# Projections in items of 128 rows, transfers issued by SyncE, and parameters loaded ahead in a language-model tower on one core

## The chip, the cores and the metric

One core of a Trainium2 chip runs the whole program in one launch. The metric is the device time of one execution in microseconds. A core has TensorE (PE), whose weight loads stand in the trace as PEld, VectorE (DVE), ScalarE (ACT), GpSimd (POOL), SyncE (SP), and 16 DMA engines that all queues share. A transfer is issued by an engine's queue (SPq, ACTq, POOLq in the trace), and that engine does nothing else for the time of the issue.

## The reference, cut to what matters

The input is 4 sequences of 512 token numbers (2048 tokens). Everything behind the embedding is C = 192 wide, in float32.

```python
def tower(x):
    x = tok_embed[x]                                  # 768 wide
    x = gelu(x @ W1.T + b1) @ W2.T + b2               # 192 wide
    x = x + mixture_attention(layer_norm(x))
    x = x + attention(layer_norm(x, ln1), causal=True)      # 12 heads of 16
    x = x + moe(layer_norm(x, ln2), experts=8, top=2)
    x = x + differential_attention(layer_norm(x))           # 24 sub-heads of 8
    x = x + gated_moe(rms_norm(x, scale), experts=16, top=4)

def mixture_attention(x):                             # 12 heads of 16
    q, k, v = x @ Wqkv + bqkv
    z = (k[..., None] - mean) / exp(0.5 * logvar)     # 192 components for each of 192 channels
    k = logsumexp(-0.5 * z**2 - 0.5 * logvar - 0.5 * log(2 pi) + log_softmax(mix_coef), axis=-1)
    return softmax(q @ k.T) / sqrt(192) @ v @ Wproj + bproj

def differential_attention(x):
    lam = exp(sum(lq1 * lk1)) - exp(sum(lq2 * lk2)) + 0.2
    a = softmax(q @ k.T / sqrt(8))                    # two maps a head
    y = (a[:, 0] - lam * a[:, 1]) @ v
    return rms_norm(y) * subln * 0.8 @ Wo + bo
```

The sketch leaves out details of the residual paths and of the experts, which the change does not touch.

## The kernel before, in words

The function `tower` writes sixteen stages one after the other; nearly every stage is one or more blocks, and a block ends for all engines together, with a barrier. A wait at the end of SP's part of a block therefore holds the whole program. Tokens lie as 16 tiles of 128 (`NT`), four to a sequence; `h` [128, 16, 192] is the running activation in SBUF.

`embed` (L114): SP loads ids and four parameters, GpSimd gathers rows of 768 for each tile, TensorE transposes them, VectorE copies them, and two products with a gelu on ScalarE between them follow, sequence by sequence.

`normalise` (L239) runs before each sublayer: VectorE combines statistics, ScalarE takes a root, VectorE scales in four quarters (in the second sublayer GpSimd adds the shift, L326), and TensorE turns the result into channel-major `xT`. The gain and the shift are loaded by SP at its start (L267, L269) and VectorE waits for them ahead of the quarters.

`project_qkv` (L353, three calls with tags p0, p1 and p2): SP loads the weights (L397). Queries and keys are made channel-major in items: an item is one half of 192 rows (96) for one batch of 512 tokens, so 8 items for the queries and 8 for the keys. For the mixture (p0) only the queries go this way; its keys, six items that stay in SBUF, and everywhere 16 items of values follow. Each q or k item is two matmuls (L445) of 96 x 512, ScalarE's bias (L507), in p2 a clamp (L486), a bf16 cast (L491), what is left (L493), a second cast by ScalarE (L518), and the last rest by VectorE (L461). So a float32 row becomes three bf16 pieces. SP sends them to DRAM (L404): three copies of a query item, three of a key item in p1, five in p2. The ring between these steps has four places (`R`).

`mixture_tables` (L521) loads three tables in seven transfers and computes scale, offset and weight columns; `mixture_keys` (L573) then sweeps 3 blocks of 8 groups of 12 pairs of components over 192 x 2048 keys. A pair (128 x 2048 words) is squared by ScalarE (L673) or, twice a group, by GpSimd (L768, L772), VectorE takes minima (L728), GpSimd or VectorE subtracts (L787, L734), ScalarE takes the exponential (L679, L683), and TensorE adds it up (L810) in a ring of 20 pairs: 16 buffers of its own (`OWN`) and four lent by `h` and the values, which SP has spilled to DRAM before. After each group the old sum is scaled by GpSimd's drop (L783), ScalarE's exponential (L701), VectorE (L752) and TensorE (L815).

`attend` (L856, tags a0, a1, a2): SP loads chunks of queries and keys, twelve transfers each (L973), four chunks ahead. A unit is a group of four heads of a batch (12 units in a0 and a1, 24 in a2). TensorE first makes scores of all tiles (L1043) from which VectorE takes maxima (L1183); GpSimd splits these in pieces (L1012 ff.), TensorE turns them (L1092), ScalarE copies the rows (L1138) and its queue writes them beside the queries (L1131), so that the second scores (L1064) come out with the maximum taken off. ScalarE takes exponentials (L1125), TensorE weighs the values (L1080). The contexts are copied (L1169), their sums moved by four transfers of ScalarE's queue (L1147), inverted, split, sent back in three more per batch (L1157) and multiplied in. All this is one hand-written order in steps `g`, in which each engine does its part of step `g` for all of these jobs; the distance between maxima and second scores is `LAG` = 14 slots.

`attention_lambda` (L1212) computes the scalar lambda in a block of its own, `head_rms` (L1244) is the differential attention's norm, `project_out` (L1330) loads its weights (L1344, L1347), adds bias and residual in one VectorE operation (L1357) and then does 16 tiles of three matmuls (L1376) with two PSUM slots, which VectorE adds up (L1362).

## Time and profile before

| | us |
|---|---|
| median of the runs | 3147.59 |
| runs, lowest and highest | 3145.33, 3152.56 |
| the profiled execution | 3155.17 |
| its span | 3153.4 |
| mean granted clock of TensorE | 0.896 |
| PE, DVE, ACT, POOL busy | 2596.3, 2152.7, 1801.4, 1575.5 |

The span is that from the first to the last instruction of the profiled execution. Of the stages, the mixture keys are the longest (1196 us), then the gated experts (463), the third attention (387), the first experts (303), and the two other attentions (203 and 182). In a profile's row the times are a start and a duration, or for a group of instructions the sum of the busy time and the mean of one in ns; what stands in brackets, or behind the last bar, is idle time of the engine just ahead, with who ended it.

### The profile page before, as it was taken

Reading aid. Unit: us, or ns where it says so; the run is one execution under the profiler, and the core shown is the slowest. Engines: PE = TensorE matmul, PEld = TensorE weight load, DVE = VectorE, ACT = ScalarE, POOL = GpSimd, SP = SyncE. Lnnn points to the kernel's source line nnn. Section 1 sums busy time; section 2 is a strip of 40 time slices with the busy share of each in tenths; the row PEclk is TensorE's granted clock in tenths of the full one; section 3 lists DMA queues with packets and bytes.
Section 4 is the critical chain, followed back from the end, with each engine's and each line's share of the span. In section 5 each row is a group of like instructions: output and inputs, shape, how many; then the busy total and the mean of one; then the engine's idle time right before and its main releaser. Section 6 shows DMA issues by size and latency. Waiting matters only on the chain. (4 is left out here: it accounts for less than half of the span.)

```text
span 3153.4 us, 36985 instructions
## 1 busy us (share of the span) xinstructions
PE 2596.3 (82%) x11736; PEld 1420.9 (45%) x11737; DVE 2152.7 (68%) x2846; ACT 1801.4 (57%) x2246; POOL 1575.5 (50%) x980
## 2 busy tenths in 40 slices
PE   7649999999998999878668856995699996469996
PEld 4323333333433333312334455992222222369996
DVE  2599999999999999367466533115777744666665
ACT  0399999999999999546334511222276660012221
POOL 2179999999999999500010002541001111036664
PEclk9779999999999999979877967996699986579997
DMA  2320000000000000142023124662422100259984
GB/s 91 113 71 0 0 1 0 10 1 0 0 1 10 0 1 0 41 96 58 5 78 75 44 87 108 153 126 78 111 48 48 33 3 4 82 132 199 200 198 123
DMA packets 111044, 191.58 MB, mean 61 GB/s; under 512 B 29514, under 2 KB 84616, under 8 KB 108800
## 3 DMA queue, kind: packets, MB, share of 16 engines
q1 hardware_dynamic: 81108, 159.20, 18.9%
q0 software_dynamic: 24320, 27.78, 5.0%
q10 hardware_dynamic: 5484, 2.96, 0.4%
q8 instruction: 68, 1.11, 0.2%
q14 instruction: 64, 0.52, 0.1%
HBM read 147.79 MB, written 43.45 MB: 61 GB/s over the span
## 5 line engine op out<-in xcount | busy, mean ns | idle before, releaser
L810 PE MATMUL mk_total<-mk_buf,ident 128*128 128x512 f32 x1856 | 823.1, 599 | 119.7 <-ACT mk_buf L679 90.7
L810 PEld LDWEIGHTS mk_total<-mk_buf,ident 128*128 128x128 f32 x1856 | 348.0, 191 | 589.6 <-issue 381.9
L787 POOL TENSOR_TENSOR mk_buf<-mk_buf,mk_neg_max 128x2048 f32<-128x2048 f32 x135 | 612.3, 4560 | 0.0
L728 DVE SCALAR_TENSOR_TENSOR mk_lowest<-mk_buf,tab,mk_lowest 128x1024 f32<-128x1024 f32 x425 | 546.7, 1286 | 46.0 <-ACT mk_buf L673 12.1
L1183 DVE TENSOR_REDUCE a_top<-a_slot 128x2 f32<-128x1024 f32 (+3 forms) x384 | 419.8, 1121 | 148.7 <-PE a_slot L1043 101.4
L1125 ACT ACTIVATE a_pt<-a_score 128x512 f32<-128x512 f32 (+3 forms) x768 | 374.8, 563 | 185.0 <-PE a_ctx L1080 67.8
L673 ACT ACTIVATE mk_buf<-keys,tab 128x1024 f32<-128x1024 f32 x388 | 458.2, 1234 | 1.9 <-PEq L537 1.9
L1770 PE MATMUL m_e_hid<-m_e_xrT,m_e_w 96*128 96x128 f32 (+1 forms) x2880 | 348.8, 278 | 0.0
L1770 PEld LDWEIGHTS m_e_hid<-m_e_xrT,m_e_w 96*128 96x128 f32 (+1 forms) x2880 | 337.5, 193 | 6.9 <-issue 3.2
L683 ACT ACTIVATE mk_buf<-mk_buf,tab 128x1024 f32<-128x1024 f32 x270 | 294.5, 1142 | 9.0 <-POOL mk_buf L787 9.0
L1043 PE MATMUL a_slot<-a_ks,a_qs 72*128 72x512 bf16 (+4 forms) x768 | 243.1, 394 | 60.8 <-DMA a_ks<-k_pieces 42.9
L1064 PE MATMUL a_score<-a_qs,a_ks 75*128 75x512 bf16 (+4 forms) x768 | 247.4, 381 | 32.6 <-ACT a_pt L1125 30.4
L1012 POOL CAST a_top_all<-a_top 128x16 bf16<-128x16 f32 x48 | 9.4, 196 | 529.4 <-PE a_score L1064 325.4
L1736 POOL DMA_INDIRECT m_sums<-m_e_y,m_put x120 | 190.3, 1586 | 142.0 <-ACT m_e_y L1868 129.4
L734 DVE SCALAR_TENSOR_TENSOR mk_buf<-mk_buf,tab,mk_snap 128x1024 f32<-128x1024 f32 x194 | 239.0, 1275 | 0.7
L1080 PE MATMUL a_ctx<-a_pt,vals 128*32 128x512 f32 (+3 forms) x1536 | 202.6, 600 | 18.9 <-ACT a_pt L1125 10.1
L1814 DVE TENSOR_TENSOR m_e_picked<-m_e_xr,m_hot 128x16 f32<-128x16 f32 (+1 forms) x120 | 20.7, 173 | 283.2 <-PE m_e_xt_ps L1755 283.2
L1856 ACT ACTIVATE m_e_gate<-m_e_glu 128x384 f32<-128x384 f32 x80 | 41.8, 523 | 257.9 <-DVE m_e_glu L1828 257.9
L679 ACT ACTIVATE mk_buf<-mk_buf 128x2048 f32<-128x2048 f32 x97 | 184.6, 1903 | 5.3 <-DVE mk_buf L734 5.3
L1779 PE MATMUL m_e_y_ps<-m_w,m_e_act_sb 128*128 x960 | 176.5, 327 | 2.3 <-DVE m_e_act_sb L1838 1.4
L1043 PEld LDWEIGHTS a_slot<-a_ks,a_qs 96*128 96x128 bf16 (+1 forms) x768 | 66.0, 102 | 223.9 <-issue 141.3
L1727 POOL DMA_INDIRECT m_e_xr<-m_x_rows,m_get x120 | 118.3, 985 | 90.1 <-DVE m_e_xrT L1816 87.8
(329 smaller groups left out, 3707.4 us busy)
## 6 DMA issues: line engine op xcount, KB each, us to landing
m_e_w<-in_moe_w SPq DMA_DIRECT2D x120, 576.0 KB
a_ks<-k_pieces SPq DMA_DIRECT2D x144, 64.0 KB, 2.7
a_qs<-q_pieces SPq DMA_DIRECT2D x132, 64.0 KB, 2.7
q_pieces<-p_piece SPq DMA_DIRECT2D x72, 96.0 KB, 1.9
a_ks<-k_pieces SPq DMA_DIRECT2D x36, 192.0 KB
a_qs<-q_pieces SPq DMA_DIRECT2D x33, 192.0 KB
m_sums<-mk_scaled SPq DMA_DIRECT2D x16, 384.0 KB, 4.8
k_pieces<-p_piece SPq DMA_DIRECT2D x64, 96.0 KB, 1.9
```

Of the source, the lines that this page charges most:

```text
L673: nc.scalar.activation(pair(q)[:, u, :], keys[:, q // (C // 2), :], ACT.Square, scale=column(0, q, u), bias=column(1, q, u)).then_inc(squa ...
L683: nc.scalar.activation(pair(q)[:, u, :], pair(q)[:, u, :], ACT.Exp, scale=-1.0, bias=column(2, q, u)).then_inc(exped, 1)
L728: nc.vector.scalar_tensor_tensor(out=out, in0=pair(q)[:, j % 2, :], scalar=column(2, q, j % 2), in1=lowest[:] if j else snap[:], op0=ALU.s ...
L734: nc.vector.scalar_tensor_tensor(out=pair(q)[:, u, :], in0=pair(q)[:, u, :], scalar=column(2, q, u), in1=snap[:], op0=ALU.subtract, op1=AL ...
L787: nc.gpsimd.tensor_tensor(pair(q), pair(q), neg_max[:, (n - 1) % 2, :].unsqueeze(1).to_broadcast([P, 2, W]), ALU.subtract).then_inc(off_po ...
L810: mm = nc.tensor.matmul(total[n % 2][:, w:w + 512], k["ident"][:], pair(q)[:, u, w:w + 512], start=p == 0 and u == 0, stop=False)
L1043: mm = nc.tensor.matmul(slot[n % 2][:, a, 0:k_to(qt)], qs[0:K0, j % R, hh * S + qt * P:hh * S + (qt + 1) * P], ks[0:K0, j % R, hh * S:hh * ...
L1064: mm = nc.tensor.matmul(score[e % 3][:, lo:S], ks[0:K0 + 3, j % R, hh * S + kt * P:hh * S + (kt + 1) * P], qs[0:K0 + 3, j % R, hh * S + lo ...
L1080: mm = nc.tensor.matmul(ctx[VP * l:VP * l + VP, lo:S], vals[:, b * TPB + kt, (4 * c + l) * VP:(4 * c + l + 1) * VP], pt[:, unit % PT, l, l ...
L1125: nc.scalar.activation(pt[:, unit % PT, l, lo:S], score[e % 3][:, lo:S], ACT.Exp, scale=scale)\
L1183: nc.vector.tensor_reduce(top[:, t % 2, qt, l:l + 2], slot[n % 2][:, :, 0:k_to(qt)], axis=AX.X, op=ALU.max).then_inc(slot_free[n % 2], 1)
L1770: mm = nc.tensor.matmul(hid[par][:, o, f * P:(f + 1) * P], w1[0:rows, r, c, o * FH + f * P:o * FH + (f + 1) * P], xrT[0:rows, par, c, :], ...
```

## The change

Five things change.

1. Parameters lie in tiles that live for the whole program (`k["par"]`). SP loads those of the first projection during `embed`, and during each `attend`, behind the loads of the first four chunks, the ones that come next (`ahead`: 11, 11 and 10 transfers). The waits for them inside `normalise`, `project_qkv`, `project_out` and `head_rms` are gone; instead SP waits for them at the end of its block.
2. The tables and the lambda are computed in `embed`. ScalarE's queue issues the seven table loads; SP the four vectors of lambda.
3. In `project_qkv` an item has 128 rows. Queries and keys of one batch are 384 rows, so three items (the middle one is 64 rows of queries and 64 of keys); in the mixture two batches of queries are three items. The number of sends is the same (24, 48, 64), as an item with two kinds of rows is sent in two parts.
4. In `attend` the rows, the sums and the reciprocals are sent by SP, in its own order of steps, and the loads of a later chunk are spread over the steps of the units.
5. `project_out` lets GpSimd add the base in four quarters and has four PSUM slots. `mixture_keys` has 15 own pair buffers instead of 16, of 19 in all, and ScalarE and GpSimd wait for the spill at the first use of a lent one.

```diff
-def embed(nc, k, sem, d, h):
+def embed(nc, k, sem, d, h, tab, neg_lambda, ahead):
...
+                for to, source in ahead:
+                    sp.dma_start(to, source).then_inc(ahead_in, 16)
+                sp.wait_ge(ahead_in, 16 * len(ahead))
...
             def _(act_):
+                act_.dma_start(mix[:], d["mix_coef"].partition_broadcast(P)).then_inc(table_in, 16)
...
+                act_.wait_ge(top_ready, 1)
+                nc.scalar.activation(emix[:], mix[:], ACT.Exp, bias=neg_top[:], accum_out=esum[:]).then_inc(exp_ready, 1)
...
             def _(dve):
...
+                dve.wait_ge(table_in, 16 * 7)
...
+                    if b == 0:
+                        finish_tables()
...
-                loads = [(wq[:], d["Wq"]), (wk[:], d["Wk"]), (wv[:], d["Wv"]), (bq[:], d["bq"]), (bk[:], d["bk"]),
-                         (bv[:], d["bv"].partition_broadcast(P))]
...
-                    for i in range(copies[what]):
-
-                        sp.wait_ge((hi_ready, mid_ready, lo_ready)[i % 3], n + 1)
-                        first = i * hd + c * hd // 2
...
+                    for i in range(3):
+
+                        sp.wait_ge((hi_ready, mid_ready, lo_ready)[i], n + 1)
+                        for lo, hi, to, first, batch in rows_of(what, c, b):
+                            for copy in range(i, to.shape[1] // hd, 3):
+                                rows = to[batch, copy * hd:(copy + 1) * hd, :, :].rearrange("d c (h s) -> (d c h) s", s=S)
+                                sp.dma_start(rows[first:first + hi - lo, :], piece[i][lo:hi, n % R, :]).then_inc(pieces_out[n % R], 16)
...
-    OWN = 16
+    OWN = 15
     RING = OWN + 4
-    LENT = 8
+    LENT = 3
...
+    def loads_at(g):
+
+        span = SLOTS * subs
+        j, i = divmod(g - LAG - 1, span)
+        j += R - 1
+        count = 2 * len(runs)
+        return [(j, n) for n in range(count) if n * span // count == i] if R <= j < CHUNKS else []
...
+                for to, source in ahead:
+                    sp.dma_start(to, source).then_inc(ahead_in, 16)
+                for g in range(G):
+                    if g and rows_at(g - 1) is not None:
+                        t = rows_at(g - 1)
+                        sp.wait_ge(taken, score_at["rows", t] + 1)
...
+                        sp.dma_start(heads_of[:, :, t % subs, :], top_rows[:]).then_inc(rows_in, 16)
+                    if g and copy_at(g - 1) is not None:
...
+                        sp.wait_ge(ctx_copied, t + 1)
...
+                    if unfold_at(g) is not None:
...
+                        sp.wait_ge(recip_split, 4 * b + 4)
...
+                    for j, i in loads_at(g):
+                        if i == 0:
+
+                            sp.wait_ge(scored, score_at["exp", subs * (j - R + 1) - 1, SLOTS - 1, 1] + 1)
+                        dst, src = list(blocks(j))[i]
+                        sp.dma_start(dst, src).then_inc(loaded[j % R], 16)
+                sp.wait_ge(ahead_in, 16 * len(ahead))
...
-                    if g and rows_at(g - 1) is not None:
-                        t = rows_at(g - 1)
-                        act.wait_ge(taken, score_at["rows", t] + 1)
...
             def _(pool):
-                nc.gpsimd.memset(wo[:], 0.0).then_inc(cleared, 1)
+                for q in range(4):
+                    part = slice(q * QT, (q + 1) * QT)
+                    nc.gpsimd.tensor_tensor(base[:, part, :], resid[:, part, :], bo[:].unsqueeze(1).to_broadcast([P, QT, C]), ALU.add)\
+                        .then_inc(based, 1)
```

## Rows read from the trace of the kernel before

**Rows 1.** Busy time by window: window, length, five engines, clock, DMA share, GB/s
```profile
141.60:153.60 12.00, 0.00 (x0) 0.00 (x0) 2.01 (x7) 3.82 (x6) 0.00 (x0) 0.54 0.32 104
153.60:1349.60 1196.00, 1056.73 (x2400) 449.86 (x2400) 1079.50 (x870) 1143.99 (x969) 1120.23 (x395) 0.98 0.03 12
...
1650.60:1832.50 181.90, 145.81 (x1212) 70.39 (x1212) 95.01 (x112) 85.20 (x217) 18.31 (x69) 0.84 0.23 55
...
2159.60:2167.10 7.50, 0.00 (x0) 0.00 (x0) 0.66 (x4) 1.49 (x2) 0.00 (x0) 0.50 0.04 3
```

**Rows 2.** Groups by line: busy us, mean ns, then idle before and its ender
```profile
L445 PE MATMUL p_slot<-xT,p_wq 96*96 96x512 f32 x32 | 17.1, 702 | 6.5 <-DMA p_bkp<-in_mix_bk_packed 6.5
L445 PE MATMUL p_slot<-x1nT,p_wq 96*96 96x512 f32 x32 | 17.0, 699 | 7.1 <-DMA p_bv<-in_ffn_bv 7.1
L445 PE MATMUL p_slot<-x3T,p_wq 96*96 96x512 f32 x32 | 16.3, 675 | 6.6 <-DMA p_bv<-in_diff_bv 6.6
L445 PE MATMUL p_slot<-x1nT,p_wk 96*96 96x512 f32 x32 | 13.9, 593 | 0.0
```

**Rows 3.** Busy time by window, start of the first projection's matmuls
```profile
102.00:109.00 7.00, 6.91 (x9) 2.54 (x10) 1.11 (x2) 0.77 (x2) 0.18 (x1) 0.54 0.05 14
```

**Rows 4.** Timeline of VectorE in the third projection: start, duration, instruction
```profile
2189.11 0.42 DVE L486 TENSOR_SCALAR p_x<-p_x 96x512 f32<-96x512 f32 x1 [0.56 <-ACT p_x L507]
...
2191.24 0.42 DVE L486 TENSOR_SCALAR p_x<-p_x 96x512 f32<-96x512 f32 x1
```

**Rows 5.** Timeline of SP's queue in the third projection
```profile
2206.51 20.07 SPq L404 DMA_DIRECT2D k_pieces<-p_piece  x40
```

**Rows 6.** Mixture keys: timelines of GpSimd and TensorE, then a group of ScalarE
```profile
1227.11 2.37 POOL L783 TENSOR_TENSOR mk_drop<-mk_neg_max 128x1024 f32<-128x1024 f32 x1 [1.04 <-DVE mk_neg_max L728]
...
1238.48 2.37 POOL L768 TENSOR_SCALAR mk_buf<-keys,tab 128x1024 f32<-128x1024 f32 x2
...
1274.27 2.37 POOL L783 TENSOR_TENSOR mk_drop<-mk_neg_max 128x1024 f32<-128x1024 f32 x1 [1.05 <-DVE mk_neg_max L728]
1276.60 31.57 POOL L787 TENSOR_TENSOR mk_buf<-mk_buf,mk_neg_max 128x2048 f32<-128x2048 f32 x7
...
1240.45 1.88 PE L815 MATMUL mk_total<-mk_scaled,ident 128*128 128x512 f32 x4
...
1257.45 3.60 PE L810 MATMUL mk_total<-vals,ident 128*128 128x512 f32 x8
...
L683 ACT ACTIVATE mk_buf<-mk_buf,tab 128x1024 f32<-128x1024 f32 x270 | 294.5, 1142 | 9.0 <-POOL mk_buf L787 9.0
```

**Rows 7.** A transfer group of ScalarE's queue, and TensorE's groups in the attentions
```profile
1447.35 1.82 ACTq L1147 DMA_DIRECT2D a_sums<-a_ctx_sb  x3
...
L1064 PE MATMUL a_score<-a_qs,a_ks 75*128 75x512 bf16 (+4 forms) x768 | 247.4, 381 | 32.6 <-ACT a_pt L1125 30.4 <-DMA a_qs<-a_top_rows 1.4 <-ACT a_top_rows L1138 0.2
...
L1080 PE MATMUL a_ctx<-a_pt,vals 128*32 128x512 f32 (+3 forms) x1536 | 202.6, 600 | 18.9 <-ACT a_pt L1125 10.1
```

**Rows 8.** Queues of SP and ScalarE at the starts of two attentions
```profile
1370.98 0.42 SPq L973 DMA_DIRECT2D a_ks<-k_pieces  x1
1371.25 1.37 ACTq L1131 DMA_DIRECT2D a_qs<-a_top_rows  x1
...
1669.69 0.78 ACTq L1131 DMA_DIRECT2D a_qs<-a_top_rows  x1
...
1672.24 0.42 SPq L973 DMA_DIRECT2D a_ks<-k_pieces  x1
```

**Rows 9.** Groups of the output projections and of the normalisations
```profile
L1376 PE MATMUL o_slot<-o_wo,yT 128*128 128x192 f32 x288 | 55.6, 363 | 16.5 <-DMA o_wo<-in_mix_Wo 5.9 <-DMA o_wo<-in_ffn_Wo 5.7 <-DMA o_wo<-in_diff_Wo 4.9
...
L326 POOL TENSOR_TENSOR x1n<-x1n,n_shift_bc 128x768 f32<-128x768 f32 x4 | 7.3, 1835 | 37.6 <-DVE x1n L315 37.6
...
L296 DVE SCALAR_TENSOR_TENSOR m_x<-x,n_mv,n_gain_bc 128x192 f32<-128x192 f32 x16 | 5.6, 414 | 2.6 <-DMA n_shift_bc<-in_ffn_ln_b 2.6
```

**Rows 10.** Busy time by window in the second attention
```profile
1726.00:1733.00 7.00, 7.00 (x41) 3.80 (x41) 3.63 (x5) 2.90 (x7) 0.00 (x0) 0.50 0.00 0
```

393 lines of the change are left out of this document (177 added, 216 removed).

## The prediction, made before the changed kernel was seen

> **What bounds the kernel now.** I read the table of the sixteen stages first [rows 1], because blocks end for all engines together: a stage that shrinks moves everything behind it, and a stage's bound is its own. Then, stage by stage, I read the groups of instructions for the idle time in front of the first matrix work, and last the timelines around those gaps. The whole profiled execution took 3155.2 us (span 3153.4), 7.6 us above the median of the three runs, 3147.6; the sum is made against 3155.2 and carried over to the median.
>
> The longest stage, the mixture keys, is 1196 us in which ScalarE (1144 us) and VectorE (1080 us) and GpSimd (1120 us) are all nearly full [rows 1]. Its work goes in 24 rounds of twelve pairs. From one drop step of GpSimd to the next it is 1274.27 - 1227.11 = 47.16 us, and there GpSimd waits 1.04 or 1.05 us for VectorE each time; ScalarE's exponentials waited for GpSimd 9.0 us in the whole stage [rows 6]. So the pace is ScalarE's, with GpSimd a little over 1 us behind it. The change takes no work from any of them, so 38% of the time can't get shorter. What it touches is the seams: two small blocks that do nothing but load and compute tables (12.0 and 7.5 us [rows 1]), the starts of the three projections, where TensorE waits 6.5, 7.1 and 6.6 us for parameters [rows 2], those of the three output projections (5.9, 5.7 and 4.9 us [rows 9]), and ScalarE's queue in the attentions, which issues transfers between exponentials.
>
> **Tables and lambda.** The two blocks vanish: -12.0 and -7.5, together -19.5 [rows 1]. Their work goes into the embedding. There ScalarE gets the 3.8 us that it did in the table block and VectorE its 2.0 us [rows 1], both in front of the first batch, where they wait for gathered rows anyway; the seven table transfers are issued by ScalarE's queue, at its start idle. If the gathers hide it all it costs 0; if none of the ScalarE time is hidden, and two new fills of GpSimd come on top, about 5. I take +2.5. Cover gone (a table landing late behind the gathers), it is those 5 and the lateness.
>
> **Projections.** Parameters now are resident. The three waits [rows 2] are 20.2 us; about 1 us each is the change of block, which stays: -17.2. Also TensorE's clock: after that idle stretch the first matmuls of the first projection ran at a granted clock of 0.54 [rows 3], that is at the lower of its two levels, and the query matmuls took 702 ns against 593 ns for the key ones of the second projection [rows 2]. Over 32 of them that is 3.5 us. Where the engine was busy at the end of the normalisation before (first and third), I take back 3.2 and 2.5 of it; in the second nothing. Ends: 0 and -10.5 for three; taken -5.7.
>
> Items: each item is 512 columns on one piece of rows, and VectorE's chain per item is the bound. In the third projection it repeats every 2191.24 - 2189.11 = 2.13 us, of which the guard is 0.42 [rows 4]; so 1.71 us without guard, as in the other two. An operation on 128 rows costs what one on 96 does, since it's the columns that set its time (all of these operate on 512). Items fall from 8 to 6, 16 to 12, 16 to 12: -2 x 1.71 = -3.4, -4 x 1.71 = -6.8, -4 x 2.13 = -8.5. But the number of sends stays at 24, 48 and 64, all by SP: 40 of them took 20.07 us, 0.50 each [rows 5]. Forty-eight are 24 us against 12 x 1.71 = 20.5 of VectorE; 64 are 32 us against 12 x 2.13 = 25.6. So the sends become late; behind them lie some 16 value items that need no send, which cover most of it in the second projection (+0.5) but not in the third (+2). Sum of the items -18.7 + 2.5 = -16.2.
>
> The page "DMA: Bandwidth & Descriptors" of the Trainium skill (rules for kernel authors) advises against two transfers to disjoint halves of the partitions, which share the same engines; the item that holds query rows below and key rows above is sent just so. By that rule those sends would bring nothing over one send. The trace has every send at 0.50 us of the queue [rows 5], whatever its rows, and the count of sends is the same before and after, so nothing of the sum hangs on it.
>
> **Mixture keys.** The ring falls from 20 to 19 slots. A squares step of GpSimd then has to wait for one pair more to be summed. At 1238.48 GpSimd would begin its squares while TensorE is still to do the sums that start at 1240.45 [rows 6]: 2.0 us later; the next squares about 1 us later. GpSimd has 1.04 us to spare in each round, and ScalarE, which sets the pace, hardly ever waits for its results: 9.0 us over 270 exponentials, against 24 rounds [rows 6]. So I take it that the pace stays and only the tail, where GpSimd subtracts seven times in 31.57 us [rows 6], begins some 2 us later. With a little for the finishing groups +3, between 0 and +6. Cover gone, see the last rival.
>
> **Attentions.** Per unit (12, 12 and 24 units) ScalarE's queue now gives out the rows transfer and four sums transfers; three of these last 1.82 us together [rows 7], and no exponential starts meanwhile. All waits of TensorE for exponentials in the three attentions are 30.4 us at the scores and 10.1 us at the contexts [rows 7]: 40.5 us bound the gain. I take about three quarters of them, 0.6 a unit: 48 x 0.6 = -29. The reciprocals' three transfers, like the sums, 9 times inside the attentions, -0.7 each: -6; 29 + 6 stays below the 40.5. At the ends of the blocks the last transfers are issued 1 us quicker in each: -3.
>
> The other side: SP must issue its first loads and then the 10 or 11 parameter transfers before the first rows transfer. In the first attention SP's loads end at 1371.4 and ScalarE's queue issued the rows at 1371.25; in the second they end at 1672.66 and the rows were issued at 1669.69 [rows 8]. An issue lasts 0.42 us [rows 8] and the sends followed each other at 0.50 [rows 5]; with 11 at 0.46 that is 5.1 us more: rows at 1376.5 and 1677.8, so +5.2 and +8.1. I take +12 for the two, nearly all of it, since TensorE's order is fixed and the scores stand in front of later maxima; the ends are 0 and +13. In the third a first chunk serves two units, so that the maxima of the first take longer against the same loads, and I put 0, at worst the +8.1 of the second. Nobody else is behind SP there than the later loads. In the steady state SP issues 17 transfers a unit, 17 x 0.46 = 7.8 us, and the second attention, the shortest, has 181.9 / 12 = 15.2 us a unit on average [rows 1]. That fits, but half of a chunk's loads come behind the rows transfer. Sum of the attentions: -29 - 6 - 3 + 12 = -26.
>
> The same page of the Trainium skill (issuing engines are not separate DMA queues) states that the engine which issues saves only the time on its own sequencer. That time is just what the trace shows lost on ScalarE, 1.82 us for three [rows 7]. By the rule alone, with SP's time worth as much, the move would be worth 0 and the whole would end 26 us later; that is the first rival.
>
> **Output projections and normalisations.** TensorE's waits for the output weights are 5.9 + 5.7 + 4.9 = 16.5 us [rows 9]; 1.5 us each are the block change and pipeline fill: -12. The base is now added by GpSimd in four parts, of which one like it (128x768) lasts 1.84 us [rows 9]; the first hides behind the first four tiles, now that there are four slots, so 0, and 2 us a stage if not. Waits for the affine parameters: -2.6 [rows 9] in the second normalisation of the block, in the two others, where more work precedes the first use, about 1 each: -4.6.
>
> **Sum.** -19.5 + 2.5 - 17.2 - 5.7 - 16.2 + 3 - 26 - 12 - 4.6 = -95.7. 3155.2 - 95.7 = 3059.5 for an execution like the profiled one, and 3147.6 - 95.7 = 3051.9 for the median: **3052 us**. What can be told from no change is about 0.2%, 6.3 us.
>
> **Rivals.**
> 1. SP's queue takes back what ScalarE's gives. For it: rows, sums and half the loads now stand in one order on one queue, and a wait for a sum holds up loads behind it. Against: 7.8 of 15.2 us. If the whole of the 26 us is lost: 3078, and with the loads of the second attention late as well up to 3090.
> 2. More gain than summed: spells at the lower clock disappear. From 1726 to 1733 TensorE was busy all 7.0 us at 0.50 [rows 10], behind a stop of ScalarE's queue; at the upper level the same is 3.5 us. Some four such spells: -10 to -20, 3037.
> 3. The fewer items don't shorten the projections, as the unchanged 24, 48 and 64 sends bound them: the 16.2 are lost and 2 more, 3070.
> 4. Slower: the ring of 19 stops ScalarE. If both squares steps of GpSimd in a round wait for a whole pair's sums (eight matmuls, 3.60 us from 1257.45 on [rows 6]) and that is passed on, a round grows by 2 x 3.60 - 1.04 = 6.2 us; over 24 rounds +148, about 3200. It decides from 95.7 / 24 = 4.0 us a round. Against it: ScalarE's 9.0 us of waits in 270 exponentials; a pair's subtraction is done well ahead of its exponential. For it: the stage has 24 rounds, so that each us a round costs 24.
>
> **Chances.** Forecast, by itself 3037 to 3067: 0.58. Rival 1: 0.14. Rival 2: 0.16. Rival 3: 0.07. Rival 4: 0.03; something unnamed 0.02. The range of 3022 to 3092 takes in the first three rivals and the bounds of the costs. Faster by over 0.2%: 0.95; within: 0.02; slower: 0.03, the last rival.
>
> **What would show it.** Right: no table and no lambda block; query matmuls starting within 1.5 us of each projection's block; VectorE's pace per item unchanged at 1.7 and 2.1 us with 12 items; TensorE's waits for exponentials under 10 us in all; the first scores of the first two attentions 4 to 8 us later behind the maxima; a round of the mixture keys still 47.2 us. Wrong: rounds of over 48 us; sends of SP that the ring of pieces waits for; score matmuls that wait for chunks or rows inside the attentions.

## The result and the profile after

The changed kernel takes 3095.8 us (median of four runs, 3094.4 to 3100.8) against 3149.7 us of the kernel before in the same runs: a ratio of 0.983, with a 95% interval of 0.9815 to 0.985, so 1.7% faster. 3052 had been forecast, and 3022 to 3092 as the range, so the time lies just above it. The profiled execution took 3100.8 us, the slowest of the four, and 54.4 less than the one of before; of the 96 us forecast 54 came.

The page of the profile says little of this by itself. The stages do, whose lengths I read from the start of each stage's first instruction in the two traces:

| stage | before | after | change | forecast |
|---|---|---|---|---|
| tables and lambda | 19.5 | 0 | -19.5 | -19.5 |
| constants, embedding, first normalisation | 96.2 | 101.9 | +5.7 | +2.5 |
| first projection | 45.2 | 33.8 | -11.4 | -12.1 |
| mixture keys | 1196.0 | 1208.4 | +12.4 | +3 |
| second projection | 49.3 | 42.7 | -6.6 | -12.4 |
| third projection | 56.9 | 49.7 | -7.2 | -14.6 |
| first attention | 203.0 | 207.3 | +4.3 | |
| second attention | 182.0 | 189.8 | +7.8 | |
| third attention | 387.4 | 365.8 | -21.6 | |
| the three attentions | 772.4 | 762.9 | -9.5 | -26 |
| output projections | 73.2 | 60.6 | -12.6 | -12 |
| later normalisations, with their loads | 59.4 | 54.6 | -4.8 | -4.6 |

The windows over five of the stages, in the columns of [rows 1]:

```profile
135.90:1344.30 1208.40, 1062.45 (x2400) 450.84 (x2400) 1079.62 (x870) 1144.76 (x969) 1119.92 (x395) 0.97 0.04 12
1344.30:1551.60 207.30, 166.51 (x828) 45.26 (x828) 131.85 (x116) 115.11 (x217) 18.33 (x69) 0.85 0.23 53
...
1594.60:1637.30 42.70, 37.35 (x112) 23.16 (x112) 26.12 (x52) 14.97 (x24) 5.81 (x2) 0.85 0.38 111
1637.30:1827.10 189.80, 141.28 (x1212) 70.37 (x1212) 95.50 (x112) 85.68 (x217) 18.32 (x69) 0.84 0.25 58
...
2206.60:2572.40 365.80, 313.80 (x1656) 91.01 (x1656) 259.05 (x224) 228.78 (x433) 44.73 (x130) 0.90 0.17 43
```

Against [rows 1] VectorE, ScalarE and GpSimd are busy as long in the mixture keys as before, within 0.8 us, and TensorE, which is not full there, 5.7 us longer; yet the stage is 12.4 us longer: that is waiting, not work. In the second attention TensorE is even busy 4.5 us less, at the same clock of 0.84, and the stage is 7.8 us longer.

What was forecast of the seams came. The page's groups have no waits for parameters in front of the query matmuls any more ([rows 2] had 20.2 us), and TensorE stands 1.75, 1.75 and 1.1 us in front of the output projections instead of 4.9 to 5.9 us ([rows 9]).

Four places did not. First the **projections**: VectorE's casts wait for a free place in the ring of pieces, which SP's sends empty. VectorE, then SP's queue, in the second projection, and last all its 48 sends in the kernel before, each of 96 rows:

```profile
1612.84 0.42 DVE L551 CAST p_piece<-p_x 128x512 bf16<-128x512 f32 x1
...
1616.28 0.43 DVE L551 CAST p_piece<-p_x 128x512 bf16<-128x512 f32 x1 [1.69 <-DMA k_pieces<-p_piece]
...
1609.59 1.94 SPq L458 DMA_DIRECT2D q_pieces<-p_piece  x4
1611.57 0.60 SPq L458 DMA_DIRECT2D k_pieces<-p_piece  x1
1612.21 0.59 SPq L458 DMA_DIRECT2D q_pieces<-p_piece  x1
...
1616.38 1.94 SPq L458 DMA_DIRECT2D q_pieces<-p_piece  x4
...
1612.61 16.48 SPq L404 DMA_DIRECT2D q_pieces<-p_piece  x24
1629.13 13.39 SPq L404 DMA_DIRECT2D k_pieces<-p_piece  x24
```

A send of 128 rows costs SP 0.45 us and one of 64 rows 0.60, each with 0.04 behind it. The row of four in 1.94 us is three whole sends and the first half one, which took 0.46; the whole one behind the last half took 0.58. So the higher price falls one send late, but on as many. A batch of twelve is six at 0.49 and six at 0.64, 1616.38 - 1609.59 = 6.79 us, and VectorE's three items are 5.1. Second the **mixture keys**, on GpSimd at the end of a block of keys:

```profile
566.28 9.04 POOL L800 TENSOR_TENSOR mk_buf<-mk_buf,mk_neg_max 128x2048 f32<-128x2048 f32 x2
580.87 2.37 POOL L781 TENSOR_SCALAR vals<-keys,tab 128x1024 f32<-128x1024 f32 x2 [5.56 <-PE mk_total L823]
...
967.95 2.37 POOL L781 TENSOR_SCALAR h<-keys,tab 128x1024 f32<-128x1024 f32 x2 [5.47 <-PE mk_total L823]
```

GpSimd stands 5.56 us for a pair of the ring, and 5.47 at the end of the next block. From one drop step to the next it is 60.8 and 60.7 us over these two places, where it was 53.6 and 54.6; all other rounds are 46.0 to 47.2 us, as before. Third the **attentions**. The copies of the rows in the steady part of the first one, after and then before, next TensorE's first wait inside it for a chunk, and SP's queue in front of that wait:

```profile
1395.80 0.59 ACT L1189 ACTIVATE a_top_rows<-a_score 12x512 bf16<-12x512 bf16 x1 [0.51 <-PE a_score L1148]
1408.10 0.59 ACT L1189 ACTIVATE a_top_rows<-a_score 12x512 bf16<-12x512 bf16 x1 [0.50 <-PE a_score L1148]
...
1398.20 0.59 ACT L1138 ACTIVATE a_top_rows<-a_score 12x512 bf16<-12x512 bf16 x1 [0.50 <-PE a_score L1092]
...
1411.20 0.59 ACT L1138 ACTIVATE a_top_rows<-a_score 12x512 bf16<-12x512 bf16 x1 [0.50 <-PE a_score L1092]
...
1429.43 0.61 PE L1099 MATMUL a_slot<-a_ks,a_qs 96*128 96x512 bf16 x2 [2.21 <-DMA a_ks<-k_pieces]
...
1423.21 2.85 SPq L1023 DMA_DIRECT2D a_recip_rows<-a_recip_pieces  x3
1426.11 0.51 SPq L1030 DMA_DIRECT2D a_ks<-k_pieces  x1
1426.66 0.41 SPq L1030 DMA_DIRECT2D a_qs<-q_pieces  x1
1427.12 0.42 SPq L1030 DMA_DIRECT2D a_ks<-k_pieces  x1
1427.65 2.58 SPq L1013 DMA_DIRECT2D a_sums<-a_ctx_sb  x4
```

A unit lasts 12.30 us where it lasted 13.0, a little more than the 0.6 forecast, and so in the third attention. In the second it gained next to nothing: the units inside the batches last 10.1 to 11.8 us, and lasted 10.9 to 11.8. And at the end of a batch the last loads of a chunk are issued behind the three reciprocal transfers, and TensorE waits. A stretch at the lower clock, a cold one, follows, in which TensorE's score matmuls start 0.43 us apart instead of 0.22. First the units in front, then this one, its cold part, and the same unit in the kernel before:

```profile
1383.50:1420.40 36.90, 35.52 (x205) 10.90 (x204) 28.66 (x26) 28.33 (x54) 2.50 (x12) 1.00 0.18 54
1420.40:1440.40 20.00, 17.52 (x72) 4.25 (x71) 11.95 (x11) 9.66 (x18) 2.24 (x8) 0.74 0.16 48
1432.00:1440.40 8.40, 8.31 (x28) 1.84 (x25) 4.27 (x4) 2.17 (x4) 0.00 (x0) 0.51 0.13 39
...
1424.20:1439.80 15.60, 13.22 (x73) 3.76 (x72) 11.61 (x11) 9.55 (x19) 2.24 (x8) 1.00 0.22 55
```

The unit from 1420.40 takes 20.0 us, of which 2.2 are the wait for the chunk; its mean clock was 0.74, and in the same unit of the kernel before, which took 15.6, it was 1.00. Fourth the **embedding**: TensorE's first transposes begin at 15.39 us, 11.18 before. GpSimd's first gather and TensorE, and last that gather in the kernel before:

```profile
7.91 1.15 POOL L181 DMA_INDIRECT rows<-in_tok_embed,ids  x1 [3.34 <-DMA ids<-in_ids]
...
15.39 1.51 PE L210 MATMUL tp<-ident,rows 128*128 128x128 f32 x6 [15.39 <-DMA rows<-in_tok_embed,ids]
...
19.69 4.19 PE L210 MATMUL tp<-ident,rows 128*128 128x128 f32 x18 [2.78 <-DMA rows<-in_tok_embed,ids]
...
6.46 1.15 POOL L157 DMA_INDIRECT rows<-in_tok_embed,ids  x1 [2.42 <-DMA ids<-in_ids]
```

### The profile page after: what moved, and what is told of

The parts are those of the page before. It is cut to its first block and busy times, and to the rows that moved or that the text cites. A ratio compares the mean times of both kernels' runs of the same rounds, so it can differ in the third digit from the quotient of the medians.

```text
span 3099.1 us, 36855 instructions
## 1 busy us (share of the span) xinstructions
PE 2567.2 (83%) x11704; PEld 1420.8 (46%) x11705; DVE 2126.6 (69%) x2808; ACT 1787.0 (58%) x2225; POOL 1595.9 (51%) x991
## 5 line engine op out<-in xcount | busy, mean ns | idle before, releaser
L823 PE MATMUL mk_total<-mk_buf,ident 128*128 128x512 f32 x1824 | 810.7, 599 | 107.1 <-ACT mk_buf L690 78.3
L739 DVE SCALAR_TENSOR_TENSOR mk_lowest<-mk_buf,tab,mk_lowest 128x1024 f32<-128x1024 f32 x418 | 537.8, 1287 | 48.7 <-ACT mk_buf L684 15.1
L684 ACT ACTIVATE mk_buf<-keys,tab 128x1024 f32<-128x1024 f32 x382 | 449.8, 1227 | 19.1 <-PEq L448 19.1
L694 ACT ACTIVATE mk_buf<-mk_buf,tab 128x1024 f32<-128x1024 f32 x268 | 291.5, 1135 | 20.7 <-POOL mk_buf L800 20.7
L1120 PE MATMUL a_score<-a_qs,a_ks 75*128 75x512 bf16 (+4 forms) x768 | 231.1, 374 | 20.9 <-DMA a_qs<-a_top_rows 15.6
L745 DVE SCALAR_TENSOR_TENSOR mk_buf<-mk_buf,tab,mk_snap 128x1024 f32<-128x1024 f32 x188 | 231.5, 1274 | 0.7
L1794 DVE TENSOR_TENSOR m_e_picked<-m_e_xr,m_hot 128x16 f32<-128x16 f32 (+1 forms) x120 | 20.7, 173 | 282.6 <-PE m_e_xt_ps L1735 282.6
L690 ACT ACTIVATE mk_buf<-mk_buf 128x2048 f32<-128x2048 f32 x94 | 178.1, 1895 | 5.7 <-DVE mk_buf L745 5.7
L823 PE MATMUL mk_total<-vals,ident 128*128 128x512 f32 x360 | 163.0, 603 | 17.7 <-ACT vals L690 11.0
```

Source lines behind the costliest of these rows:

```text
L684: nc.scalar.activation(pair(q)[:, u, :], keys[:, q // (C // 2), :], ACT.Square, scale=column(0, q, u), bias=column(1, q, u)).then_inc(squa ...
L694: nc.scalar.activation(pair(q)[:, u, :], pair(q)[:, u, :], ACT.Exp, scale=-1.0, bias=column(2, q, u)).then_inc(exped, 1)
L739: nc.vector.scalar_tensor_tensor(out=out, in0=pair(q)[:, j % 2, :], scalar=column(2, q, j % 2), in1=lowest[:] if j else snap[:], op0=ALU.s ...
L745: nc.vector.scalar_tensor_tensor(out=pair(q)[:, u, :], in0=pair(q)[:, u, :], scalar=column(2, q, u), in1=snap[:], op0=ALU.subtract, op1=AL ...
L823: mm = nc.tensor.matmul(total[n % 2][:, w:w + 512], k["ident"][:], pair(q)[:, u, w:w + 512], start=p == 0 and u == 0, stop=False)
L1120: mm = nc.tensor.matmul(score[e % 3][:, lo:S], ks[0:K0 + 3, j % R, hh * S + kt * P:hh * S + (kt + 1) * P], qs[0:K0 + 3, j % R, hh * S + lo ...
```

## The experiments

Stages of one profile each are compared, since most medians lie as near to each other as the runs of one kernel do. How far a stage moves by itself is seen where several kernels have the same code in it. The kernel before and its two variants take 182.0, 181.0 and 173.9 us for the second attention, and 387.4, 381.0 and 382.0 for the third. The changed kernel and those of its variants that leave a stage alone take 87.7 to 90.9 for the embedding, 1205.1 to 1208.8 for the mixture keys with 19 pairs, 42.3 to 43.2 and 47.9 to 49.9 for the second and third projection, and 206.6 to 207.8, 189.8 to 191.0 and 360.7 to 367.9 for the three attentions. A difference inside these spans shows nothing. The medians, and the ratios to the kernel before in the same runs (the changed kernel has 0.983; the intervals are 0.002 to 0.004 to either side):

| run | median, us | ratio |
|---|---|---|
| before_mk19 | 3161.5 | 1.003 |
| before_ring8 | 3144.5 | 0.998 |
| mk20_shared | 3087.5 | 0.980 |
| proj_ring8 | 3094.6 | 0.981 |
| pool_sends | 3084.7 | 0.978 |
| memset16 | 3099.0 | 0.981 |
| memset_early | 3099.5 | 0.983 |
| on_act | 3109.1 | 0.987 |
| ahead_late | 3088.9 | 0.979 |
| loads_fast | 3091.5 | 0.980 |
| rows_act | 3092.2 | 0.981 |
| embed_late | 3096.1 | 0.981 |
| embed_order | 3096.4 | 0.982 |
| combined | 3044.4 | 0.966 |
| combined2 | 3035.0 | 0.963 |

### Mixture keys

The kernel before, with `OWN` 15 instead of 16 and `LENT` 3 instead of 8.

> The kernel before with one edit: the ring of the mixture keys has 19 pairs (15 own, 3 before the lent ones) instead of 20. Theory: the changed kernel lost 12.4 us in this stage, all of it where one block of keys ends and the next begins (two rounds of 54.4 + 49.9 us in place of 50.9 + 47.2), because the ring is one pair shorter and GpSimd's squares wait there for TensorE; so this kernel is 12 to 13 us slower than before, about 3160 us, with the same two long rounds. Rival (my forecast): steady rounds unharmed, 0 to 3 us in all and those at the end, and the 12 us come from something else in the changed kernel, such as the waits for the spill: then 0 to 3 us.

1206.7 us in the stage (1196.0), 3161.5 us in the median, a ratio of 1.0031 (1.0012 to 1.005). GpSimd's wait is there with the same size:

```profile
599.20 2.37 POOL L768 TENSOR_SCALAR vals<-keys,tab 128x1024 f32<-128x1024 f32 x2 [5.54 <-PE mk_total L810]
```

Then the changed kernel with 20 pairs, which fit in when a pair's buffer takes the place of parameters that nobody needs meanwhile:

```diff
+    pool = k["pool"] = sb("par_pool", [P, 2048], F32)
...
+        part = pool[0:rows, at:at + max(halves, 1) * n]
...
-    OWN = 15
+    OWN = 16
...
-    LENT = 3
+    LENT = 8
...
-                return buf[:, s - 4]
+                return buf[:, s - 4] if s - 4 < OWN - 1 else last_buf
```

> The changed kernel with the ring of the mixture keys back at 20 pairs (16 own, 8 before the lent ones). The sixteenth buffer shares its memory with the resident parameters and the statistics, which are dead in this stage. Theory: the stage returns from 1207 us to 1196, its rounds at the two ends of blocks to 50.9 and 47.2 us, the rest of the kernel is as it was: -11 us, about 3085. Rival: the waits for the spill, which the two engines now make by themselves, are the 11 us: then it stays at 1207.

1196.2 us in the stage, 3087.5 in the median (ratio 0.980). The timeline of GpSimd over the same place has no wait:

```profile
560.54 13.61 POOL L808 TENSOR_TENSOR mk_buf<-mk_buf,mk_neg_max 128x2048 f32<-128x2048 f32 x3
574.09 2.42 POOL L789 TENSOR_SCALAR par_pool<-keys,tab 128x1024 f32<-128x1024 f32 x2
```

One pair of the ring, with the place of the lent ones in it (`LENT`), is worth 10.7 us in the kernel before and 12.1 in the changed one (9 to 13 by its other variants), some 6 at each of two block ends: the rounds there are back at 53.6 and 54.7 us. The waits for the spill, which are still in this kernel, cost nothing.

### Projections

Eight places in the ring of pieces, first in the kernel before, then in the changed one (`R = 4` becomes `R = 8`).

> The kernel before with eight places instead of four in the ring of pieces of all three projections. Theory: before, VectorE's pace of 1.7 and 2.1 us an item and SP's sends were nearly equal, so that VectorE waited 0.5 us in all for a free place; a longer ring gives 0 to 1 us a projection. Rival: SP's queue alone set the time of the projections in both kernels; then a longer ring frees the values from it and gains 3 or more us in the second and third.

48.4 us in the second projection (49.3) and 58.2 in the third (56.9): no gain that stands out. The ratio of 0.9977 (0.9955 to 0.9999), some 7 us, isn't explained by the projections: in the profile 8.1 us less stand in the second attention, whose code is untouched.

> The changed kernel with eight places instead of four in the ring of pieces of all three projections. Theory: with 128-row items VectorE needs 3 x 1.68 = 5.0 us a batch but SP's twelve sends need 6.8 (second projection), and 6.4 against 9.1 (third); the ring of four makes VectorE, and with it the values behind, wait for SP. With eight places the values run beside the sends and the block ends with SP's last send: -5 to -8 us in the second, -4 to -6 in the third projection, 0 in the first; about 3084 in all. Rival: the projections are held by the first item and by matmuls at the low clock; then the ring changes nothing.

38.2 us (42.7) and 46.9 (49.7): -4.5 and -2.8. VectorE no longer waits, the casts follow at 1.72 us, and in the second projection VectorE's last values (1631.8) and SP's last sends (issued till 1632.3) now end together; the next stage begins at 1634.2. That is less than expected, since the sends themselves got no faster and end the stage now. In the median of the whole the gain hardly shows: 3094.6 us, and in its profile the stages ahead of the first projection are 2.8 us longer.

Then the key halves of the mixed items, 3 of 12 sends a batch in the second and 5 of 16 in the third projection, go to GpSimd's queue:

```diff
-                        for lo, hi, to, first, batch in rows_of(what, c, b):
+                        for lo, hi, to, first, batch in [x for x in rows_of(what, c, b) if x[0] == 0 or what == "q"]:
...
+                for n, (what, c, b) in enumerate(splits):
+                    for i in range(3) if c == 1 and what == "qk" else ():
...
+                                pool.dma_start(rows[first:first + hi - lo, :], piece[i][lo:hi, n % R, :]).then_inc(pool_out[n % R], 16)
```

> The changed kernel in which the key half of each mixed item (12 of 48 sends in the second projection, 20 of 64 in the third) is sent by GpSimd's queue and the rest by SP. Theory: SP's queue sets the pace, as a half send costs it 0.64 us and a full one 0.49; with 9 sends a batch (4.7 us) in the second and 11 (5.8 us) in the third, VectorE's 5.0 and 6.4 us a batch decide, and it doesn't wait for pieces: second projection -6, third -7 us; this is what I had forecast for the items. Rival: the two queues share what is behind them and GpSimd's sends are slow to issue: under 2 us.

36.2 and 42.5 us, -6.6 and -7.2, as expected; 3084.7 in the median. That brings both to 13.1 and 14.4 us under the kernel before, which is what I had forecast for the change (12.4 and 14.6). GpSimd issues one in 0.52 us, so it is no slower at it than SP with its 0.60:

```profile
1603.50 0.52 POOL L499 DMA_DIRECT2D k_pieces<-p_piece  x1 [0.71 <-DVE p_piece L543]
```

One more thing stood in the profile after. The first cast of the first projection lasts 2.75 us, with GpSimd's clearing of the values beside it, which before ran while TensorE waited for weights:

```profile
102.17 5.22 POOL L475 MEMSET vals<- 128x6144 f32 x1 [61.03 <-POOLq L321]
...
104.92 2.75 DVE L551 CAST p_piece<-p_x 128x512 bf16<-128x512 f32 x1 [5.46 <-ACT p_x L568]
```

First the clearing in sixteen operations, then (second run) all of it in the embedding, for the first projection alone:

```diff
-                nc.gpsimd.memset(vals[:], 0.0).then_inc(ones_set, 1)
+                for t in range(NT):
+                    last = nc.gpsimd.memset(vals[:, t, :], 0.0)
+                last.then_inc(ones_set, 1)
```

> The changed kernel with GpSimd's clearing of the values (one operation of 5.2 us at the start of each projection) cut into sixteen. Theory: VectorE's first cast took 2.75 us in place of 0.42 because it ran into GpSimd's long operation, which holds the port that both use, and went on when that ended; with pieces of 0.3 us the first cast takes under 1 us, and the first and third projections start their chain 2 us sooner: -2 us each at most, -0.5 in the second; 3 to 4 us in all, less where SP's sends catch up with it. Rival: the first cast is long for another reason (a first use, a late input): it stays at 2.75.

The cast lasts 3.35 us and ends 0.3 us behind the sixteenth operation. These follow each other without a gap, and the cast, which began at the eighth, did not get in between any two of them.

> The changed kernel with the clearing of the first projection's values done by GpSimd in the embedding, behind its last gather; the second and third projections as they were. With sixteen pieces and no gap between them the first cast stayed at 3.35 us and ended with the last piece. Theory: a VectorE operation of this form does not run beside GpSimd's filling, whatever its size; without it the first cast takes 0.42 us and the first projection is 2 to 3 us shorter (31 to 32 us instead of 33.7), unless another engine or SP's 24 sends hold it. Rival: the cast is long because it is the first; it stays at 2.7 us.

```profile
105.85 0.43 DVE L555 CAST p_piece<-p_x 128x512 bf16<-128x512 f32 x1 [5.76 <-ACT p_x L572]
```

0.43 us: the cast was long because of GpSimd's filling, and waited for its end. (In the changed kernel's other two projections the clearing ends while the first cast is there too, and this lasts 0.95 and 0.61 us.) But the stage stays at 33.7 us; the 2.3 us were not on its path, and my 2 to 3 us were wrong.

### Attentions

Rows, sums and reciprocals back on ScalarE's queue (the `sp.` of those blocks becomes `act.`, at their old places); loads ahead and spread as in the changed kernel.

> The changed kernel with the rows, sums and reciprocal transfers issued by ScalarE's queue as in the kernel before; SP still loads parameters ahead and spreads the later chunks. My forecast of the move: 29 + 6 us gained in the units, 12 lost at two starts. By it this kernel shows units of 13.05 us instead of 12.30 in the first attention, its starts 3.7 and 7.3 us earlier, and no late chunk in the middle. Theory now: the move of the queue gains 0.7 us a unit but loses at the batch ends, where three reciprocal and four sums transfers stand in front of a chunk's last loads; so first and second attention are 10 to 20 us shorter here in starts and batch ends and 8 longer in units, the third 18 us longer. In all within 10 us of the changed kernel. Rival: the late chunks come from spreading the loads, not from the queue: then the batch ends stay long here too.

204.6, 177.6 and 382.5 us. The units are 13.0 us again, the first starts no longer late (14.2 and 13.1 us from the first rows to the second, 18.2 and 20.3 in the changed kernel). TensorE's waits in the second attention are for ScalarE, not for transfers:

```profile
PE a_score L1096 <- ACT a_pt L1157: 10.1, 17, 0.9
PE a_slot L1075 <- DMA a_ks<-k_pieces: 8.1, 1, 8.1
```

So against it the changed kernel's move of the queue gives -16.7 us in the third attention and takes 2.7 and 12.2 in the other two: by these stages it is worth 1.8 us in all. But the profiled execution of this run was the fastest of its four (3100.2 us, the others 3107.5 to 3119.9), that of the changed kernel the slowest of its four. By the medians, 3109.1 and 3095.8 us, it is worth 13. So these runs leave it at 2 to 13 us, where I had forecast 26. The rival that the late chunks come from spreading the loads alone falls: with the same spread the batch ends of the first attention are 15.6 and 17.2 us, in the kernel before 15.6 and 15.7, in the changed one 20.0 and 19.1.

The parameters behind the first rows transfer:

```diff
-                for to, source in ahead:
-                    sp.dma_start(to, source).then_inc(ahead_in, 16)
...
                         sp.dma_start(heads_of[:, :, t % subs, :], top_rows[:]).then_inc(rows_in, 16)
+                        for to, source in ahead if t == 0 else ():
+                            sp.dma_start(to, source).then_inc(ahead_in, 16)
```

> The changed kernel with the 10 or 11 parameter loads of each attention issued by SP behind its first rows transfer instead of ahead of it. Theory: the first scores of the first and second attention came 3.7 and 7.3 us late because that transfer stood behind them; so -3.5 us in the first, -7 in the second, 0 in the third: -10 in all. Rival: the loads delay the chunk loads of the next units by as much, and only the place of the wait moves: under 3 us in all.

204.6 us (-2.7), 186.1 (-3.7), 361.7 (-4.1). The first two are gains; the third is not shown, since eight kernels with the same code there have 360.7 to 367.9 us, and their first two units last 15.2 to 18.5 and 12.3 to 14.8 us (here 16.4 and 12.4). So some 6 us of the 10 came, and the median is 6.9 us lower. In the second attention TensorE still waits 4.3 us for the first rows (8.1 in the changed kernel; the waits for chunks are the same 23 us in both): the rows were copied at 1652.7 us, but SP was issuing the first four chunks until 1655.5, and those stand in front of them too.

The loads of a chunk in half the steps (`n * span // count` becomes `n * span // (2 * count)`):

> The changed kernel with a later chunk's twelve loads given out over the first half of the steps of a unit instead of all of them. Theory: TensorE's waits for chunks inside the attentions (4.4 us in the first, some 15 in the second) and the stretches at the lower clock behind them (first attention 0.74 and 0.84 at the batch ends, where it was 1.00 before) come from the last loads standing behind reciprocals and sums; with loads 4 steps earlier these waits vanish: first attention -6 us, second -8, third 0 to -2. Rival: SP's queue is simply full, so the sums and rows are then late instead: 0 or slower.

200.8 us (-6.6), 192.5 (+2.7), 364.6 (-1.2). The waits inside the first two attentions for chunks are gone, but the second got them back at the rows. TensorE's waits there:

```profile
PE a_score L1120 <- DMA a_qs<-a_top_rows: 24.3, 10, 8.3
...
PE a_slot L1099 <- DMA a_ks<-k_pieces: 7.9, 1, 7.9
```

Both theories had a part: the first attention went by mine, the second, where SP must issue 17 transfers in units of 10 to 11 us, by the rival. Then only the rows go back to ScalarE's queue, with fast loads and the parameters behind the first steps:

```diff
+                    if g and rows_at(g - 1) is not None:
+                        t = rows_at(g - 1)
+                        act.wait_ge(taken, score_at["rows", t] + 1)
+                        heads_of = qs[K0:K0 + 3, (t // subs) % R, :].rearrange("i (l s t) -> i l s t", s=subs, t=S)
+                        act.dma_start(heads_of[:, :, t % subs, :], top_rows[:]).then_inc(rows_in, 16)
```

> The changed kernel with the rows transfer back on ScalarE's queue, sums and reciprocals on SP's, the chunk's loads in the first half of a unit's steps. Theory: SP has room for sums, reciprocals and early loads, but not for a rows transfer for which TensorE waits within a step; so waits for chunks and for rows both vanish: first attention 197 to 200 us (207), second 172 to 178 (190), third 360 to 366 (366); about 3075 in all. Rival: the gain per unit came from the rows transfer's leaving ScalarE; then units return to 13.0 us and the third attention is 380.

193.2 and 170.3 us, -14.1 and -19.5; the units of the first keep 12.3 us, so the gain of the move is that of the sums and reciprocals, not of the rows. But the third attention takes 385.2, +19.4. There ScalarE's queue issued the rows at 2249.24 us and they landed at 2254.5:

```profile
2247.52 0.35 SPq L1025 DMA_DIRECT2D a_ks<-k_pieces  x1
...
2249.24 0.74 ACTq L1182 DMA_DIRECT2D a_qs<-a_top_rows  x1
...
2254.57 0.98 PE L1115 MATMUL a_score<-a_qs,a_ks 75*128 75x512 bf16 x2 [1.94 <-DMA a_qs<-a_top_rows]
2255.48 1.94 PE L1131 MATMUL a_ctx<-a_pt,vals 128*32 128x512 f32 x8
```

Just before, six loads of 192 KB each had gone out within some 3 us, three times the size of those of the other attentions, and the DMA share from 2247 to 2254 us is 0.68. TensorE waited nine times in the stage for the transfer of 12 KB, 15.5 us in all, and here a cold stretch followed (the last row: 1.94 us for what takes 1.06). Neither half of the edit does this alone: in that attention TensorE waits 0.9 us for rows in loads_fast, where SP issues only three of the six loads ahead of the rows, and 2.4 us in on_act, where the loads are spread.

### Embedding

VectorE's table steps behind the first sequence's copies (the wait for the tables, the two operations and the wait for the vectors move into a function that is called there, and the rest one sequence later).

> The changed kernel with VectorE's first steps on the tables and on lambda (and its waits for their loads) moved behind the copies of the first sequence, and the last steps behind the second. Theory: the 6.8 us that the embedding became longer are VectorE standing at 12.5 to 19.1 us for the tables and for the four lambda vectors, whose loads are queued behind others, while the first transposed rows are ready; so the embedding gets 5 to 7 us shorter. Rival: the gathers themselves are late, since eleven more loads share the DMA engines with them; then under 2 us.

88.1 us (87.8): nothing. The first transposes still began at 15.57, so my theory fell: the gathers are late whatever VectorE does. Then also the loads held back:

```diff
+                sp.wait_ge(gathered[TPB - 1], 16)
                 for i in range(4):
                     sp.dma_start(vecs[:, i, :], d["diff"]["lambdas"][i, :].partition_broadcast(P)).then_inc(vecs_in, 16)
...
             def _(act_):
+                act_.wait_ge(gathered[TPB - 1], 16)
```

> The changed kernel with the table loads of ScalarE's queue and SP's lambda and parameter loads held back until the first sequence's four gathers have landed, and VectorE's work on them moved behind the copies as in the run before. That run showed that VectorE's waits cost nothing: the first gather landed 7.5 us after its issue, in the kernel before 4.7, and it was issued 1.4 us later. Theory: the sixteen loads that were added share the DMA engines with the first gathers, and TensorE waits 18 us instead of 11 for rows; held back, the first transposes start near 12.5 us and the embedding is 4 to 6 us shorter (83 us instead of 88 to 90). Rival: the later ids and the two new fills of GpSimd are the cause: then 0 to 1 us, and the first gather lands late as it did.

The first transposes begin at 12.45 us, which is the theory's number, but the stage is 89.1: VectorE now stood for the tables, and TensorE for it.

```profile
12.45 4.78 PE L211 MATMUL tp<-ident,rows 128*128 128x128 f32 x24 [12.45 <-DMA rows<-in_tok_embed,ids]
...
35.73 2.79 PE L211 MATMUL tp<-ident,rows 128*128 128x128 f32 x12 [5.59 <-DVE rowsT L294]
```

### Together

The ring of 20, GpSimd's sends, the held loads with VectorE's work two sequences on, and in `attend` the rows by ScalarE's queue and fast loads where a chunk serves one unit, the changed kernel's order where it serves two.

> The changed kernel with what the runs point to: ring of 20 by sharing, key halves of mixed items sent by GpSimd's queue, parameters ahead behind the first sums' step, in the first two attentions rows by ScalarE's queue and loads in half the steps (third as in the changed kernel), table and lambda loads held back behind the first gathers and VectorE's work on them behind the second and third sequence. Sum from the stages of the runs: mixture keys -11, projections -6.5 and -7.2, attentions -14, -19.5 and -4, embedding -6 (the run that held the loads back had its first transposes at 12.45 us, as forecast, and lost that again because VectorE stood 5.6 us for the late tables; two sequences later they are there): -68 in all, 3028 us. Rival: the gains collide, as the third attention's rows did with early loads (5.3 us from issue to landing instead of about 2.4, +19 us in that stage); then 10 to 20 us less.

3044.4 us in the median (ratio 0.966, 0.9633 to 0.9687). The stages add up (mixture keys 1196.4, projections 36.4 and 42.3, attentions 194.3, 170.8 and 361.4), all but the embedding, 89.1: TensorE waited 6.85 us for ScalarE's gelu, which stood behind the exponentials on the tables.

```profile
39.06 12.74 PE L226 MATMUL hid<-rowsT,w 128*96 128x512 f32 x24 [6.85 <-ACT act L254]
```

These move too, behind the gelus of the second sequence:

```diff
-                act_.wait_ge(top_ready, 1)
...
+                    if b == 1:
+                        act_.wait_ge(top_ready, 1)
+                        nc.scalar.activation(emix[:], mix[:], ACT.Exp, bias=neg_top[:], accum_out=esum[:]).then_inc(exp_ready, 1)
```

> The combined kernel with ScalarE's four operations on the tables and lambda moved behind the gelus of the second sequence. In the combined kernel the first transposes began at 12.0 us, but ScalarE stood in front of its first gelu for VectorE's table step, which came at 33.7, and TensorE waited 6.85 us for that gelu: the embedding stayed at 89.1. Theory: the loads' place and the place of the work on them cost 7 us together and neither alone shows it; now the embedding is 81 to 83 us and the whole 6 to 8 us under the combined kernel, about 3037. Rival: the fill of GpSimd and late gathers of the later sequences set it: 86 or more.

The embedding is 81.6 us, 81.0 before the change, and the whole 3035.0 us (3034.1 to 3038.2), a ratio to the kernel before of 0.963 (0.9604 to 0.9655). It beats both kernels and is 2% under the changed one.

## Why the prediction was wrong

Direction and likeliest mechanism were right, the size was not: 54 us came of 96. By its own steps:

**Tables and lambda.** -19.5, as worked out. **Their place in the embedding.** +7.3 us with the constants, 1.6 of it given back by the normalisation behind, where I took +2.5 and about 5 with a lateness that I left without a price. The step that failed is "where they wait for gathered rows anyway". It counted the engines' time as free there and did not count that sixteen added loads share the DMA engines with just those gathers: TensorE's first transpose came 7.5 us behind the issue of the first gather instead of 4.7, and that issue was 1.4 us later. With the loads held back the first is 5.6 us and the issue 0.4 us later (embed_order). "the seven table transfers are issued by ScalarE's queue, at its start idle" priced the issuing and not the carrying. Holding the loads alone gained nothing, as the engines then stood for the tables; only with their work two sequences later as well (combined2) is the stage back at 81.6 us.

**Projections.** The waits for parameters and the warm start came: the first one is 11.4 us shorter against 12.1. The items brought nothing in the second and third. The waits and the clock alone were to bring 6.1 and 8.1 us there, and 6.6 and 7.2 came. The step that failed is the price of a send. I took 0.50 us and 24 and 32 us for all; they took 29.9 and 38.7 us from the first to the last in the kernel before, next to VectorE's 27.5 and 34.1, and 29.7 and 38.6 us after, because a send of 64 rows costs 0.60 and a batch has six or eight of them. So the items' -15.3 us of these two projections, -12.8 with what I took for late sends, were lost to SP, as rival 3 had it (3070 us, given 0.07). The prediction had read 0.50 us a send "whatever its rows" from [rows 5]; but all the sends of the kernel before have 96 rows, so those rows could not tell the price of 64. That the values behind would cover it was wrong as well: with four places in the ring VectorE, and so the values, wait for SP. In the prediction I had weighed the rule of the Trainium skill, "DMA: Bandwidth & Descriptors" (rules for kernel authors), against sending the two halves of the partitions apart, and said that nothing of the sum hung on it, as the number of sends stays. The rule speaks of the engines behind the queue. Here the cost was seen ahead of them, as 0.60 us an issue where a whole one has 0.45, and it decides the stage: with the key halves on another queue (pool_sends) both projections came to what I had forecast.

**Mixture keys.** +12.4 against +3. That steady rounds would not change was right (46.0 to 47.2 us in both). The step that failed is "a little for the finishing groups": I read the waits off one steady round and priced the ends of the blocks by it. There TensorE stops 2.8 us for ScalarE, which computes the logarithm; with 20 pairs GpSimd did not notice, with 19 it stands 5.6 us for the pair that it needs. ScalarE's waits for GpSimd, whose 9.0 us I had taken as a proof of slack, went to 20.7.

**Attentions.** -9.5 against -26. The gain per unit was right in the first and third (12.30 against 13.0 us); TensorE's waits for exponentials in all three fell from 40.5 us to 13.0. In the second the unit gained next to nothing: 10.7 us of such waits went, and 15.1 us of waits for chunks came. The late starts were right too: the first gap between two rows grew by 3.7 us in the first and by 7.3 in the second, against 12 in sum. The step that failed is "That fits, but half of a chunk's loads come behind the rows transfer"; what came is rival 1's mechanism, given 0.14. I had compared 7.8 us of issuing with the mean of 15.2 us a unit in the second attention. The mean contains the start and the end; the units in between last 10 to 12 us, and at the end of a batch SP has three more transfers. Three of the four longest waits for chunks cost more than their length: the units with them (2.2, 1.9, 3.3 and 4.5 us) are 4.4, 3.4, 1.8 and 6.1 us longer than the same ones before, and the clock in the first of them shows why. Between on_act and the changed kernel the queue's move is worth 1.8 us by the stages and 13 by the medians. The other section that I had cited from the Trainium skill, "DMA: Bandwidth & Descriptors" (issuing engines are not separate DMA queues), says that the engine which issues saves only its own sequencer's time; I had worked out 0 for the move from it. The runs lie between 0 and my 26 and decide for neither, and the third attention alone gained 16.7 us.

**Output projections and normalisations.** -12.6 and -4.8 against -12 and -4.6. GpSimd's four parts of the base are hidden, as said.

The four misses have one sign: +3.2 in the embedding, +9.4 in the mixture keys, +13.2 in the two projections, +16.5 in the attentions. Together they are 42 us, about what is missing. Each time something was moved to a queue or a buffer that was thought to have room, and its room had been read from an average.

What stays open is why a send of 64 rows takes SP longer than one of 128. It isn't the change of the destination between query and key rows: in the first projection both halves go to the query pieces, and take 0.60 us too. The second attention's scatter from 174 to 182 us with its code unedited goes with its mean clock (0.89 at 174, 0.85 and 0.84 at 181 and 182); whether that is the whole of it was not tried, nor where the 3 us of scatter in the embedding come from.

## What to carry to other kernels

When a queue takes over work, compare its issues with the shortest unit and with the end of a batch, not with the mean. Count a moved load twice, once for the queue that issues it and once for the transfers that run beside it. A shorter ring is not free because steady rounds have slack: look for the places where its consumer stops. Here two such places cost 12 us, and the other rounds nothing.

## What the runs showed of the hardware

- A send's issue took SP 0.45 us at 128 rows and 0.60 at 64 (0.42 to 0.45 at 96), the same 512 columns of bf16 in each, and the 0.60 fell on the send behind the short one; GpSimd's queue issued the 64-row ones in 0.52.
- A VectorE cast that took 0.42 us elsewhere took 2.75 and 3.35 us beside GpSimd's filling of memory and ended 0.3 us behind it, in one long operation or sixteen short ones.
- A transfer of 12 KB took some 5.3 us from issue to the instruction that waited for it, right behind six loads of 192 KB on another engine's queue, and the same transfer of the changed kernel cost TensorE no wait in that stage but one of 1.4 us.
- Behind a wait of 2.2 us of TensorE the granted clock was 0.51 for 8.4 us, the lower of its two levels; the unit of 20.0 us had a mean of 0.74 and was 4.4 us longer than its counterpart at 1.00, twice the wait.
